# Cross attention on one core: row maxima copied into the score banks by ScalarE, and a rearranged schedule

## What was changed

- Minus the maximum is no longer a fourth product of every chunk. Once a phase two products (`spread_max`) make it for both heads in the double bank `pair`; ScalarE keeps it in SBUF (`keep_seed`) and copies it into each chunk's `st` bank ahead of its scores (`seed_scores`), which then accumulate onto it.
- The three `aux` banks become `pair` (two banks) and `single`. Sweeps of all but the first phase run in `pair`, one before and one after the two scores of a group, and a third at the end of each of the first five groups; `st` holds scores alone.
- GpSimd multiplies by the reciprocals and makes the heads' low part; ScalarE first copies the denominators out (`keep_denominators`), and VectorE takes the reciprocals in four quarters.
- The output projection of phase n runs in phase n + 2, that of the phase before the last behind the main loop.

The diff, cut to its core:

```diff
+        for g in range(BLOCKS):
+            sweeps = [(("sweep", s), PAIR) for s in sweeps_of(BLOCKS * n + g) if s < SWEEPS * PHASES]
+            order += sweeps[:2]
+            if g == 0 and prepares(n):
+                order += [(("q", n + 2), SINGLE), (("k", n + 2, 0), (0,))]
+            if g in (1, 3) and values_of(n):
+                order += [(("v", values_of(n), 2 * (n % 2) + g // 2), SINGLE)]
+            if g == 2 and prepares(n):
+                order += [(("k", n + 2, 1), SINGLE)]
+            if g == turn_group(n):
+                order += [(("max", n + 1), (0,))]
+            if g == 1 and n >= 2:
+                order += [(("out", n - 2, 0), (1,)), (("out", n - 2, 1), (0,))]
+            if g == spread_group(n):
+                order += [(("seed", n + 1), PAIR)]
+            if g == 3 and turns_second(n):
+                order += [(("turn", 1, 2 * (n - 1)), (0,)), (("turn", 1, 2 * (n - 1) + 1), (1,))]
+            if g == 0 and n:
+                order += [(("den", n - 1), SINGLE)]
+            order += sweeps[2:]
+    last = PHASES - 1
+    return order + [(("out", last - 1, 0), (0,)), (("out", last - 1, 1), (1,)), (("den", last), SINGLE),
+                    (("out", last, 0), (0,)), (("out", last, 1), (1,))]
...
+        def sweep_banks(s):
+            return st[s % 2] if s < FIRST else pair
...
+            def normalise(n):
+                eng.wait_ge(heads_kept, n + 1)
+                eng.wait_ge(recip_done, QT * (n + 1))
+                eng.tensor_tensor(o_norm[:, :], o_raw[:, :], den[:, :], ALU.mult).then_inc(norm_done, 1)
+
+            def heads_lo(n):
+                eng.wait_ge(o_hi, n + 1)
+                eng.tensor_tensor(o_part[1][:, :], o_norm[:, :], o_part[0][:, :].bitcast(F32),
+                                  ALU.subtract).then_inc(o_lo, 1)
+
...
             for n in range(PHASES):
+                if n >= 2:
+                    if n >= 3:
+                        eng.wait_ge(aux_done, USE["out", n - 3, 1] + 1)
+                    split_wo(n - 2)
+                add_chunk(n, 1)
+                if n + 3 < PHASES:
+                    eng.wait_ge(aux_done, USE["k", n + 1, 1] + 1)
+                    split_wqk(n + 3)
...
-                if n + 3 < PHASES:
-                    eng.wait_ge(aux_done, USE["k", n + 1, 1] + 1)
-                    split_wqk(n + 3)
-                for kt in range(4, KT):
-                    add_chunk(n, kt)
-                if n == PAIRS + 1:
+                add_chunk(n, 4)
+                add_chunk(n, 5)
+                add_chunk(n, 6)
+                if n:
+                    normalise(n - 1)
+                add_chunk(n, 7)
+                if n == PAIRS + 2:
                     deviation(0)
+            eng.wait_ge(aux_done, USE["out", PHASES - 3, 1] + 1)
+            split_wo(PHASES - 2)
+            heads_lo(PHASES - 2)
             eng.wait_ge(aux_done, USE["out", PHASES - 2, 1] + 1)
             split_wo(PHASES - 1)
+            normalise(PHASES - 1)
+            heads_lo(PHASES - 1)
             deviation(1)
...
                 n, i = divmod(s, SWEEPS)
                 if n >= PHASES:
                     return
-                qt, half = divmod(i, 2)
-                if i == 0:
-                    eng.wait_ge(qk_hi, 3 * n + 3)
-                if s >= AHEAD:
-                    eng.wait_ge(exp_done, s - AHEAD + 1)
+                half, qt = divmod(i, QT)
+                if qt == 0:
+                    eng.wait_ge(qk_hi, 3 * n + 2 + half)
+                if s >= FIRST:
+                    take(("sweep", s))
                 elif s >= 2:
                     eng.wait_ge(piece_done, s - 1)
                 qh, kh = q[n % 3][0], k[n % 3][0]
+                to = sweep_banks(s)
                 for head in range(2):
                     rows = slice(head * DH, (head + 1) * DH)
...
+            def spread_max(n):
+                to = take(("seed", n))
+                eng.wait_ge(negrow_done, n + 1)
+                for head in range(2):
+                    last = nc.tensor.matmul(to[:, head * 512:(head + 1) * 512], half_ones[head][:, :],
+                                            negrow[:, :, :].rearrange("p t c -> p (t c)"), start=True, stop=True)
+                last.then_inc(aux_done, 1)
+
             def scores(c):
                 n, kt = divmod(c, KT)
                 if kt == 0:
                     eng.wait_ge(qk_lo, 3 * n + 3)
-                if c + AHEAD - 2 < SWEEPS * PHASES:
-                    eng.wait_ge(piece_done, c + AHEAD - 1)
-                else:
-                    eng.wait_ge(exp_done, c - 1)
+                eng.wait_ge(seeded, c + 1)
                 (qh, ql), (kh, kl) = q[n % 3], k[n % 3]
                 keys = slice(kt * P, (kt + 1) * P)
-                for i, (left, right) in enumerate(((kh, qh), (kl, qh), (kh, ql))):
+                for left, right in ((kh, qh), (kl, qh), (kh, ql)):
                     for head in range(2):
                         rows = slice(head * DH, (head + 1) * DH)
-                        nc.tensor.matmul(st_bank(c % 2, head), left[rows, keys], right[rows, :],
-                                         start=(i == 0), stop=False)
-                if kt == 0:
-                    eng.wait_ge(negrow_done, n + 1)
-                for head in range(2):
-                    rows = slice(head * DH, (head + 1) * DH)
-                    last = nc.tensor.matmul(st_bank(c % 2, head), ones_r[rows, :],
-                                            negrow[n % 2][rows, :, :].rearrange("p t c -> p (t c)"),
-                                            start=False, stop=True)
+                        last = nc.tensor.matmul(st_bank(c % 2, head), left[rows, keys], right[rows, :],
+                                                start=False, stop=left is kh and right is ql, skip_group_check=True)
                 last.then_inc(st_done, 1)
 
             def times_v(c):
...
             for n in range(PHASES):
                 for g in range(BLOCKS):
                     c = KT * n + 2 * g
+                    sweeps = sweeps_of(BLOCKS * n + g)
+                    sweep(sweeps[0])
                     scores(c)
                     scores(c + 1)
+                    sweep(sweeps[1])
                     if g == 0 and prepares(n):
                         project_q(n + 2)
                         project_k(n + 2, 0)
-                    if g == 1 and prepares(n):
+                    if g in (1, 3) and values_of(n):
+                        project_v(values_of(n), 2 * (n % 2) + g // 2)
+                    if g == 2 and prepares(n):
                         project_k(n + 2, 1)
-                    if g in (1, 2) and values_of(n):
-                        project_v(values_of(n), 2 * (n % 2) + g - 1)
-                    if g == 2 and turns_second(n):
+                    if g == turn_group(n):
+                        max_rows(n + 1)
+                    if g == 1 and n >= 2:
+                        project_out(n - 2, 0)
+                        project_out(n - 2, 1)
+                    if g == spread_group(n):
+                        spread_max(n + 1)
+                    if g == 3 and turns_second(n):
                         turn(1, 2 * (n - 1))
-                    if g == 3:
-                        if n:
-                            project_out(n - 1, 0)
-                            project_out(n - 1, 1)
-                        if n + 1 < PHASES:
-                            max_rows(n + 1)
-                        if turns_second(n):
-                            turn(1, 2 * (n - 1) + 1)
-                    sweep(c + AHEAD)
-                    sweep(c + AHEAD + 1)
+                        turn(1, 2 * (n - 1) + 1)
                     times_v(c)
                     times_v(c + 1)
                     if g == 0 and n:
                         denominators(n - 1)
+                    for s in sweeps[2:]:
+                        sweep(s)
+            project_out(PHASES - 2, 0)
+            project_out(PHASES - 2, 1)
             denominators(PHASES - 1)
             project_out(PHASES - 1, 0)
             project_out(PHASES - 1, 1)
...
+            def keep_denominators(n):
+                eng.wait_ge(aux_done, USE["den", n] + 1)
+                if n:
+                    eng.wait_ge(norm_done, n)
+                nc.scalar.activation(den[:, :], bank(("den", n))[:, :], ACT.Copy).then_inc(den_kept, 1)
+
             def heads_hi(n):
                 eng.wait_ge(norm_done, n + 1)
-                nc.scalar.activation(o_part[0][:, :], bank(("den", n))[:, :], ACT.Copy).then_inc(o_hi, 1)
+                nc.scalar.activation(o_part[0][:, :], o_norm[:, :], ACT.Copy).then_inc(o_hi, 1)
...
+            def keep_seed(n):
+                eng.wait_ge(aux_done, USE["seed", n] + 1)
+                nc.scalar.activation(seed[n % 2][:, :, :], pair[:, :].rearrange("p (h q) -> p h q", h=2),
+                                     ACT.Copy).then_inc(seed_kept, 1)
+
```

(219 more changed lines are left out.)

76 lines of the change are left out of this document (20 added, 56 removed).

## The computation

```python
qh = (q @ W_qs).reshape(B, Lq, 16, 64)      # q: (2, 512, 256)
kh = (k @ W_ks).reshape(B, Lk, 16, 64)      # k: (2, 1024, 256)
vh = (v @ W_vs).reshape(B, Lk, 16, 64)      # v is the same tensor as k
attn = softmax(einsum('bqhd,bkhd->bhqk', qh, kh) / 8, axis=-1)
out = einsum('bhqk,bkhd->bqhd', attn, vh).reshape(B, Lq, 1024) @ fc_w + fc_b
x = out + q
out = (x - mean(x)) * rsqrt(var(x) + 1e-5) * ln_g + ln_b
```

## Baseline

| | before |
|---|---|
| median of 3 runs | 507.66 us |
| profiled execution: time, span | 506.96 us, 505.1 us |
| mean granted TensorE clock | 0.982 of full speed |
| PE busy | 473.1 us (94%) |
| PE weight loads | 280.2 us (55%) |
| GpSimd (POOL) busy | 337.6 us (67%) |
| VectorE (DVE) busy | 316.6 us (63%) |
| ScalarE (ACT) busy | 201.9 us (40%) |
| share of PE in the chain that ended last | 88% |

### Profiler output for the unedited kernel

The page is one execution under the profiler, slowest core; times in us unless marked ns, Lnnn a source line. Parts: engine busy times, 40 slices in busy tenths (PEclk is TensorE's granted clock), DMA queues, the critical chain, the costliest instruction groups (busy, mean ns, idle before and its releaser), DMA issues.

```text
span 505.1 us, 6935 instructions
## 1 busy us (share of the span) xinstructions
PE 473.1 (94%) x2784; PEld 280.2 (55%) x2784; DVE 316.6 (63%) x335; ACT 201.9 (40%) x253; POOL 337.6 (67%) x207
## 2 busy tenths in 40 slices
PE   4989999999999999999999989999999999989932
PEld 4755566566556656655655656555565665534412
DVE  3665475666856566585756657576766668675345
ACT  3333444354344434434434344443443443444410
POOL 4516757696675867867586866878488765767951
PEclk9999999999999999999999999999999999999975
DMA  8400010000100000000100001000100000000101
GB/s 280 133 4 1 21 32 21 13 22 0 32 21 12 22 25 28 1 10 22 32 22 12 21 1 34 19 10 22 32 21 12 1 1 12 1 12 0 53 0 42
DMA packets 14799, 13.41 MB, mean 27 GB/s; under 512 B 1072, under 2 KB 13744, under 8 KB 14768
## 3 DMA queue, kind: packets, MB, share of 16 engines
q1 hardware_dynamic: 14768, 12.98, 8.1%
HBM read 11.93 MB, written 1.05 MB: 26 GB/s over the span
## 4 chain that ended last, share of the span: by engine, by line
PE 88%; DVE 4%; POOL 3%; ACT 2%; DMA 1%; issue 1%; POOLq 0%; SPq 0%; DVEq 0%; ACTq 0%
PE heads L438 22%; PE st L418 19%; PE aux L353 14%; PE aux L377 10%; PE st L396 8%; PE st L424 5%; PE aux L459 5%; POOL ksum L279 3%; PE aux L447 3%; ACT probs L564 2%; PE aux L344 1%; DMA y<-in_x 1%; DVE piece L641 1%; DVE aux L662 1%; DVE stats L688 1%
## 5 line engine op out<-in xcount | busy, mean ns | idle before, releaser
L279 POOL TENSOR_TENSOR ksum<-ksum,probs 128x1024 f32<-128x1024 f32 x96 | 228.4, 2379 | 96.8 <-ACT probs L564 89.6
L564 ACT ACTIVATE probs<-st 128x1024 f32<-128x1024 f32 x128 | 127.1, 1027 | 174.8 <-PE st L424 174.3
L641 DVE TENSOR_REDUCE piece<-st 128x2 f32<-128x1024 f32 x128 | 150.9, 1220 | 57.5 <-PE st L396 57.5
L438 PE MATMUL heads<-probs,v 128*64 128x512 f32 x512 | 124.1, 605 | 0.8 <-ACT probs L564 0.8
L438 PEld LDWEIGHTS heads<-probs,v 128*64 128x64 f32 x512 | 30.8, 136 | 61.2 <-issue 57.6
L279 POOL TENSOR_TENSOR ksum<-probs 128x1024 f32<-128x1024 f32 x16 | 38.2, 2391 | 38.5 <-ACT probs L564 38.5
L418 PE MATMUL st<-q_hi,k_hi 64*128 64x512 f32 x256 | 59.2, 456 | 3.5 <-DVE piece L641 3.1
L662 DVE RECIPROCAL aux<-aux 128x512 f32<-128x512 f32 x16 | 53.9, 3367 | 13.2 <-PE aux L447 13.0
L418 PEld LDWEIGHTS st<-q_hi,k_hi 64*128 64x128 f32 x256 | 24.5, 183 | 62.4 <-DVE piece L641 41.2
L396 PE MATMUL st<-k_hi,q_hi 64*128 64x512 f32 x256 | 49.6, 453 | 3.5 <-ACT probs L564 2.2
L418 PE MATMUL st<-q_lo,k_hi 64*128 64x512 f32 x256 | 51.5, 391 | 0.0
(11 more groups left out here) (69 smaller groups left out, 605.7 us busy)
## 6 DMA issues: line engine op xcount, KB each, us to landing
wqk_raw<-in_L_xattn_W_qs SPq DMA_DIRECT2D x16, 128.0 KB, 2.1
wqk_raw<-in_L_xattn_W_ks SPq DMA_DIRECT2D x16, 128.0 KB, 2.3
ctx_raw<-in_ctx SPq DMA_DIRECT2D x4, 512.0 KB, 7.1
wv_raw<-in_L_xattn_W_vs SPq DMA_DIRECT2D x8, 256.0 KB, 3.2
wo_raw<-in_L_xattn_fc_w SPq DMA_DIRECT2D x16, 128.0 KB, 2.0
y<-in_x SPq DMA_DIRECT2D x2, 512.0 KB, 5.7
out<-y SPq DMA_DIRECT2D x2, 512.0 KB, 2.8
fcb_row<-in_L_xattn_fc_b SPq DMA_DIRECT2D x1, 128.0 KB, 6.9
```

Source lines behind the costliest of these rows:

```text
L279: eng.tensor_tensor(ksum[n % 2][:, :, :], left[:, :, :], probs[c % 4][:, :, :], ALU.add).then_inc(ksum_done, 1)
L438: last = nc.tensor.matmul(heads[head * DH:(head + 1) * DH, :], v[n // 2 % 2][:, kt, at:at + DH], probs[c % 4][:, head, :], start=(kt == 0) ...
L564: nc.scalar.activation(probs[c % 4][:, :, :], st[c % 2][:, :].rearrange("p (h q) -> p h q", h=2), ACT.Exp).then_inc(exp_done, 1)
L641: nc.vector.tensor_reduce(piece[n % 2][:, half, :, qt], st[s % 2][:, :].rearrange("p (h k) -> p h k", h=2), AX.X, ALU.max, negate=True).th ...
```

## Forecast, written ahead of the run

TensorE, busy nearly without a gap, was taken to bound the kernel where the change acts; terms of -20 + 12 - 6 + 2 + 3 + 5 = -4 us, leaned a little lower, gave 500 us, range 488 to 514.

## On the chip

The kernel now needs 14.8% more time.

The changed kernel takes 583.29 us (median of 4 runs, 580.96 to 584.49), against 507.69 us for the kernel before on the same chip: 1.148 times as long, with a 95% interval of 1.144 to 1.152. It is 75.6 us slower.

What follows compares the result with a forecast made beforehand.

Steps and rivals of the forecast that it cites:

- The step that failed: On GpSimd: 32 added half-size operations, near 40 us on top of 338, were forecast to stay below the span.
- The gain from the removed product: On TensorE: dropping the maximum's product from 128 chunks saves 29.4 us, spreading it costs 9 us; net 20 us.
- the 12 us given back by the shared bank pair: Between a group's two sweeps: TensorE waits 0.2 us for the reduction to free the pair, in each of 60 groups.
- the sum's steady terms: On TensorE: -20 us product, +12 us pair waits, -6 us product-kind changes, +2 us transposed maximum and output projections sharing the bank.
- The 6 us for fewer changes of product kind: On TensorE: a sweep beside the scores saves one change a group, 0.33 us between starts becoming 0.23; 6 us saved.
- still under TensorE: On ScalarE: 128 copies add 131 us, seeds and denominators 26 us, bringing it to about 360 us, below TensorE.
- Start and tail, 3 and 5 us: Before the first score, seed preparation costs 3 us; in the tail, denominator copy, slower GpSimd operations and late projection cost 5.
- The way to the other side: VectorE reaches reductions late, the single pair delays TensorE; one microsecond more per phase gives about 515 us; slower given 0.21.

## Afterwards

### Why the prediction was wrong

- **The main cause: where one GpSimd operation stands in its queue.** The change reorders GpSimd's program, in lines that the cut diff leaves out: the split of the v weights of an even phase, at the phase's start before, comes behind the third running sum. That sum needs the exponential of the fourth chunk, whose scores TensorE issues just ahead of the v projection. So TensorE stands at the projection while ScalarE finishes the exponentials and GpSimd works off what is ahead of the split (q and k parts and the heads' low part, 3.1 us, and two sums, 4.8 us) and the split itself (2 us): 56.8 us in seven stands of up to 9.8 us, after which TensorE works some microseconds at half clock. With the split moved forward by itself the kernel took 517.6 us instead of 583.3; with only that split put behind the third running sum, the kernel before took 563.0 us instead of 507.7. These two runs show the cause from both sides. A stand is 5.6 us on average in the old kernel with its split so placed and 8.1 in the changed one.
- **The step that failed** is the one on GpSimd: "GpSimd gains 32 half-size operations, near 40 us on top of 338: also below the span". Its size was right (337.6 to 376.6 us busy, 39 us), and it was no bound on the time. A sum of busy times says whether an engine can keep up on average, not whether one result is there when another engine's program asks for it. The reordering was not followed, and the sum has no term for a wait of TensorE on GpSimd; undoing that one move gave back 65.7 of the 75.6 us. The Trainium skill (Trainium Architecture — The Big Picture, Inside one NeuronCore) says that every engine has its own instruction stream and that they meet only through semaphores. The traces agree: in phase 8 the exponentials were complete at 320.05, yet TensorE did none of the products with v, which stand behind the projection in its program, until the projection started at 328.78.
- **The late loads** were a part of it. The output weights' split moved a phase later, but their load kept its place in SyncE's queue, and GpSimd waited 28.4 us for q and k weights, most of it for loads queued behind that one; with the output load one turn later it waited 8.1 us. Mended alone this gave 7.3 us (575.95 us), and on top of the moved split 5.6 us (517.6 to 512.0). That last kernel, with both orders mended, is the one by which the remaining terms can be judged.
- **The gain from the removed product** (29.4 us less, 9 us back for spreading the maximum, "the net is 20 us") and **the 12 us given back by the shared bank pair**, "0.2 us in each of 60 groups". The mechanism held and the size of what is given back was short. With both orders mended, most phases from the fifth on took 27.8 us instead of 28.7, 0.9 to 1.0 us less; the sum's steady terms (20 less, 12 and 2 back, 6 less) make 12 us, under 0.8 us a phase. Putting a fourth product back into that kernel cost 11.7 us where 128 pairs at 0.23 us make 29.4: nearly 18 us of such a product, 0.28 us a group, are covered by other waits. In the one group read, 0.19 us are the wait for the pair, as forecast. The 6 us for fewer changes of product kind were not tested by themselves.
- **ScalarE, "still under TensorE".** Held: 339.5 us busy, where 360 were forecast, and with its 128 copies left out the changed kernel still took 581.9 us.
- **Start and tail, 3 and 5 us:** the start was well short, the tail a little. With both orders mended, start and phase 0 took 8.8 us more than before (69.77 against 60.95). In its trace TensorE stood 3.5 us in four places between 30.9 and 35.9 us, while the first maximum was spread, kept and copied; the granted clock then was 0.50 from 36 to 38 us; and it stood 4.0 us in three places where a group's third sweep is followed at once by the next group's first in the same pair, for which the forecast has no term. What follows the last copy of heads took 6.2 us more (28.05 against 21.82). In the trace of the changed kernel the last denominators start at 560.42, behind the late output projection of the phase before, which had itself stood 7.31 us for GpSimd's low part. These 15 us are why the mended kernel is still 0.8% behind the kernel before, in spite of the faster phases. Their parts were read from the traces, not tested.
- **The way to the other side** was sought at VectorE: late reductions, one microsecond more in each phase, 515 us. VectorE was not late: all of TensorE's stands for reductions from the pair come to 7.0 us in six.

### What to carry to other kernels

When a diff moves operations within an engine's program, list for each moved result who waits for it and what its new predecessors wait for; if one of these predecessors needs something that the waiting engine issued just before, that engine waits for the whole chain, less the work that it has in between, however idle both engines are. Do the same for a load whose release moves: everything queued behind it moves too. Busy shares settle only whether an engine keeps up, and a product that is removed from a full engine is worth its distance between starts only until the next wait becomes the bound (here 11.7 of 29.4 us).

### What the hardware showed that was not expected

A stand costs more than its length. Windows of the changed kernel around the stand of phase 8 (window, its length, busy time and instructions of each engine, granted clock, DMA):

```profile
319.00:322.00 3.00, 0.00 (x0) 0.00 (x0) 1.22 (x1) 1.05 (x2) 2.92 (x4) 1.00 0.00 0
322.00:324.00 2.00, 0.00 (x0) 0.00 (x0) 0.00 (x0) 0.00 (x0) 2.00 (x1) 0.97 0.00 0
324.00:326.00 2.00, 0.00 (x0) 0.00 (x0) 0.00 (x0) 0.00 (x0) 1.86 (x2) 0.50 0.00 0
...
333.00:334.00 1.00, 1.00 (x6) 1.00 (x6) 0.69 (x1) 1.00 (x2) 0.00 (x0) 0.50 0.00 0
334.00:335.00 1.00, 1.00 (x7) 0.50 (x7) 0.60 (x1) 0.18 (x1) 0.00 (x0) 0.94 0.00 0
```

TensorE last worked at 318.96. The granted clock was still full at 322, was 0.50 (1.2 of 2.4 GHz) from 324, and stayed there while TensorE had work again from 328.78 until about 334. By the distances of the same pairs, 0.43 us here and 0.24 at the full clock, these 5.3 us of matmuls would have taken about 3 us (an estimate). The Trainium skill (TensorE: Matmul & The Clock Gate, What's actually happening) describes a gate that halves the clock after idleness and releases it after sustained work; this trace agrees. In the kernel before with only the v split put behind the third running sum, stands of 5.6 us brought the same (mean granted clock 0.937 instead of 0.982): 17.9 us of added busy time beside 39.1 us of stands.
